# Four graph attention layers: row weights through a DRAM line, transposes for layer 0's sums, three of eight blocks in rounded parts

### Which function is being tuned?

```python
h1 = h @ a[:d]
h2 = h @ a[d:]
e = leaky_relu(h1 + h2.T, negative_slope=0.01)
attention = where(adj > 0, e, NEG_BIG)
attention = softmax(attention, axis=1)
x = layernorm(x + attention @ h)
```

### Which lines change?

Of every eight blocks of layer 0, five stay in float32 and three are split, in the order 0, 1, 5, 2, 3, 6, 4, 7 (5 to 7 split); the rings of split blocks go from 4 to 6 and of high and low parts from 2 to 3. The mask has two slots in layer 0 instead of four, so a piece also waits for the piece two before it. ScalarE's list of a part is put in another order. After the first superblock of layers 0, 2 and 3, ScalarE writes the 512 row weights to a line in DRAM, reads it back into all partitions and copies it to PSUM. Layer 0's sums are turned back by transposes.

```diff
-SPLITS0 = 4
-HALVES0 = 2
+SPLITS0 = 6
+HALVES0 = 3
+SLOTS0 = 2
+OCT = 8
+F8 = 5
+ORDER0 = [0, 1, 5, 2, 3, 6, 4, 7]
...
-        mask = sb("mask", [P, PARTS, TILES * PCOLS], U8)
+        mask = sb("mask", [P, SLOTS0, TILES * PCOLS], U8)
...
+        w_rows = sb("w_rows", [P, W], F32)
...
+        mask_b = sb("mask_b", [P, PARTS - SLOTS0, TILES * PCOLS], U8)
...
-        def is_split0(c, b):
-            return b == 1 and c % 2 == 1
+        def at0(c, b):
+            n = 2 * c + b
+            return OCT * (n // OCT) + ORDER0[n % OCT]
+        def is_split0(k):
+            return k % OCT >= F8
...
 def keep_piece(s, m, t):
...
-                if t == 0 and not (isinstance(s, int) and s == 0):
-
-                    act.wait_ge(split0_made, split0_count(s - 1, QUADS * (m + 1)))
-                    act.wait_ge(mask_saved[m], 16 * s)
+                if t == 0 and m >= SLOTS0:
+
+                    act.wait_ge(split0_made, split0_count(s, PS * (m - SLOTS0 + 1)))
+                    act.wait_ge(mask_saved[m - SLOTS0], 16 * (s + 1))
+                elif t == 0 and not (isinstance(s, int) and s == 0):
+
+                    act.wait_ge(split0_made, split0_count(s - 1, PS * (m + SLOTS0 + 1)))
+                    act.wait_ge(mask_saved[m + SLOTS0], 16 * s)
...
+            def line_w(l, s):
+
+                if l > 1:
+                    act.wait_ge(w_made, early_w(l) + (1 if isinstance(s, int) else 2))
+                with nc.allow_non_contiguous_dma(reason="512 numbers"):
+                    act.dma_start(w_line.rearrange("(t p) -> p t", p=P), wcol[:, bass.ds(TILES * s, TILES)])\
+                        .then_inc(w_lined, 16)
+
+            def lay_w(l, s):
+
+                n = line_count(l, s)
+                act.wait_ge(w_lined, 16 * n)
+                act.sem_inc(act_waited, 1)
+                act.wait_ge(w_spread, w_count(l, s))
+                act.dma_start(w_rows[:, :], w_line.rearrange("(a w) -> a w", a=1).broadcast_to([P, W])).then_inc(w_laid, 16)
+
+            def copy_w(l, s):
+
+                act.wait_ge(w_laid, 16 * line_count(l, s))
+                act.sem_inc(act_waited, 1)
+                nc.scalar.activation(w_sums(s), w_rows[:, :], ACT.Copy).then_inc(w_spread, 1)
...
 def superblock0(s, first, last):          # ScalarE; the old order stands above
...
+                    squash_next(3, 1)
+                    high_weights0(s, m, 1)
+                    if m == 0 and not first:
+                        keep_sums(0, s - 1)
+                    keep_next(0)
+                    high_weights0(s, m, 2)
+                    keep_next(1)
+                    squash_next(1)
+                    keep_next(2)
+                    high_weights0(s, m, 3)
+                    keep_next(3)
+                    high_weights0(s, m, 4)
+                    squash_next(2)
+                    high_weights0(s, m, 5)
+                    if not end or not last:
+                        high_weights0(s if not end else s + 1, (m + 1) % PARTS, 0)
                     if m == 0 and not last:
-                        high_diag(0, s + 1)
...
+                        exp_w(s + 1)
+                        line_w(0, s + 1)
+                    if m == 1 and not last:
+                        lay_w(0, s + 1)
                     if m == 1 and not first:
                         normalise(0, s - 1)
+                    if m == 2 and not last:
+                        copy_w(0, s + 1)
...
 def superblock(l, s, first, last):        # ScalarE, layers 2 and 3
...
-                    if c == 3 and not last:
-                        make_diag(l, s + 1)
+                    if not last and c in (3, 10, 18):
+                        {3: line_w, 10: lay_w, 18: copy_w}[c](l, s + 1)
...
                                           # TensorE
-                        if m == 2 and c == 5 and not last:
-                            spread_w(0, s + 1)
...
                 for t in range(TILES):
-                    last = pe.matmul(NAT[:, t, 0:VC], aggr[:, t * P:(t + 1) * P], Wnat[l][:, :],
-                                     start=t % 2 == 0, stop=True, skip_group_check=True)
+                    if l == 0:
+                        last = pe.transpose(NAT[:, t, 0:D], aggr[:, t * P:(t + 1) * P], ident[:, :])
+                    else:
+                        last = pe.matmul(NAT[:, t, 0:VC], aggr[:, t * P:(t + 1) * P], Wnat[l][:, :],
+                                         start=t % 2 == 0, stop=True, skip_group_check=True)
...
-                    if l > 1 and c == 6 and not last:
-                        spread_w(l, s + 1)
...
                                           # VectorE, the sums read back
                 for t in range(TILES):
-                    z = nc.vector.scalar_tensor_tensor(Z[:, t, :], got[:, t, 0:D], rinv[:, t:t + 1], G[:, t, :],
-                                                       ALU.mult, ALU.add)
+                    z = nc.vector.scalar_tensor_tensor(Z[:, t, 0:features], got[:, t, 0:features], rinv[:, t:t + 1],
+                                                       G[:, t, 0:features], ALU.mult, ALU.add)
+                if l == 0:
+                    z = nc.vector.tensor_copy(Z[:, :, DL], G[:, :, DL])
```

More of the change, by code:

```diff
@@ L14 @@
 RING = 8
-SPLITS0 = 4
-HALVES0 = 2
+SPLITS0 = 6
[4 more added lines that the diff above has]
+ORDER0 = [0, 1, 5, 2, 3, 6, 4, 7]
 QB = 4
 QUADS = PB // QB
+OCTS = PB // OCT
+S8 = OCT - F8
+PF = OCTS * F8
+PS = OCTS * S8
+THIRDS = [0, 3, 6, 8, 10]
+SIXTHS = [0, 2, 4, 5, 6]
 LAYERS = 4
@@ L77, in gat4 @@
         arows = {l: sb(f"arows{l}", [P, 2, D], F32) for l in (1, 2, 3)}
-        Wnat = {l: sb(f"Wnat{l}", [P, VC], F32) for l in range(LAYERS)}
+        Wnat = {l: sb(f"Wnat{l}", [P, VC], F32) for l in range(1, LAYERS)}
         bias_rows = {1: sb("bias1", [P, D], F32), 2: sb("bias2", [P, D], F32)}
@@ L130, in gat4 @@
             low0 = sb("low0", [P, HALVES0, W], F32R, stack)
-            y0 = sb("y0", [P, 3 * NB // QB, D], F32, stack)
-            y0_r = sb("y0_r", [P, NB // QB, 2, D], F32R, stack)
-            y0_raw = sb("y0_raw", [P, QUADS, D], F32, stack)
+            y0 = sb("y0", [P, PARTS * PF, D], F32, stack)
+            y0_r = sb("y0_r", [P, PARTS * PS, 2, D], F32R, stack)
+            y0_raw = sb("y0_raw", [P, PS, D], F32, stack)
             arows[0] = sb("arows0", [P, 2, D], F32, stack)
@@ L239, in gat4 @@
         diag_made = sem("diag_made")
+        w_lined = sem("w_lined")
+        w_laid = sem("w_laid")
         w_spread = sem("w_spread")
@@ L251, in gat4, with words_of, quads_of @@
         adj_v = adj.rearrange("(s p b) (m j) -> s b m p j", p=P, b=QB, m=PARTS)
-        words = mask[:, :, :].bitcast(I32)
+        def words_of(m):
+            return (mask[:, m, :] if m < SLOTS0 else mask_b[:, m - SLOTS0, :]).bitcast(I32)
+        def quads_of(l, m):
+            part = mask[:, m % SLOTS0, :] if l == 0 or m < SLOTS0 else mask_b[:, m - SLOTS0, :]
+            return part.rearrange("p (t c i b) -> p t c i b", t=TILES, c=QUADS, b=QB)
         turned = mask[:, :, :].rearrange("p m (t w) -> p m t w", t=TILES).bitcast(F32)
-        quads = mask[:, :, :].rearrange("p m (t c i b) -> p m t c i b", t=TILES, c=QUADS, b=QB)
         bytes32 = bytes_in[:, :, :].bitcast(F32)
@@ L286, in w_count, with line_count, split0_of, fulls_of @@
             return s_before[l] + s
-        def is_split0(c, b):
-            return b == 1 and c % 2 == 1
+        def line_count(l, s):
+            return HAS_S.index(l) * (S - 1) + s
+        def at0(c, b):
[3 more added lines that the diff above has]
+            return k % OCT >= F8
         def full0_of(m, k):
-            return 3 * (m * QUADS + k // QB) + k % QB
+            return m * PF + k // OCT * F8 + k % OCT
         def full0_count(s, f):
-            return s * 3 * PARTS * QUADS + f
-        def split0_of(m, c):
-            return m * QUADS + c // 2
+            return s * PARTS * PF + f
+        def split0_of(m, k):
+            return m * PS + k // OCT * S8 + k % OCT - F8
         def split0_count(s, n):
-            return s * PARTS * QUADS + n
+            return s * PARTS * PS + n
+        def fulls_of(j):
+            return [OCT * (i // F8) + i % F8 for i in range(THIRDS[j], THIRDS[j + 1])]
         def split_count(l, s, c):
@@ L373, in load_part @@
                 if l == 1 and isinstance(s, int):
-                    sp.wait_ge(split0_made, split0_count(S - 1, QUADS * (m + 1)))
+                    if m < SLOTS0:
+                        sp.wait_ge(mask_saved[m + SLOTS0], 16 * S)
+                        sp.wait_ge(split0_made, split0_count(S - 1, PS * (m + SLOTS0 + 1)))
+                    else:
+                        sp.wait_ge(full0_free, RING + full0_count(S, 0))
                 elif l == 1 or (l == 2 and isinstance(s, int)):
@@ L407, in norm, with low_w @@
                 nc.gpsimd.tensor_tensor(shift[:, :], minus[:, :], rstd[:, :], ALU.mult).then_inc(norm_ready, 1)
-            def low_w(n, columns):
```

(106 more changed lines are left out.)

64 lines of the change are left out of this document (20 added, 44 removed).

### Where does the old version spend its time?

The page is one execution under the profiler, slowest core; times in us unless marked ns, Lnnn a source line. Parts: engine busy times, 40 slices in busy tenths (PEclk is TensorE's granted clock), DMA queues, the critical chain, the costliest instruction groups (busy, mean ns, idle before and its releaser), DMA issues.

```text
span 3219.3 us, 47171 instructions
## 1 busy us (share of the span) xinstructions
PE 3142.4 (98%) x11295; PEld 1982.9 (62%) x11295; DVE 3017.8 (94%) x6607; ACT 1654.6 (51%) x2796; POOL 1849.0 (57%) x1538
## 2 busy tenths in 40 slices
PE   6999999999997999999899999999999999999998
PEld 4555555555554788888566666666655565656655
DVE  7989999999987999999999999999999999999998
ACT  6778778778774300001644444444464444444543
POOL 2333333433433311121887888888788778788876
PEclk9999999999998999999999999999999999999999
DMA  8888988888984344444122222222222222222220
GB/s 319 358 344 344 361 350 339 356 355 337 359 353 176 125 150 153 145 145 152 71 85 83 97 85 94 85 81 85 86 80 82 85 81 85 81 98 81 91 79 32
DMA packets 87377, 559.24 MB, mean 174 GB/s; under 512 B 10384, under 2 KB 11536, under 8 KB 21776
## 3 DMA queue, kind: packets, MB, share of 16 engines
q1 hardware_dynamic: 75840, 541.10, 44.0%
q10 hardware_dynamic: 11472, 17.44, 1.5%
HBM read 474.62 MB, written 71.30 MB: 170 GB/s over the span
## 4 chain that ended last, share of the span: by engine, by line
PE 67%; POOL 12%; issue 11%; DVE 8%; ACT 2%; DMA 0%; POOLq 0%; DVEq 0%; ACTq 0%
PE ps L970 20%; PE ps L1027 14%; PE ps L1033 13%; POOL split_lo L433 11%; PE ps L964 4%; PE ps L1042 4%; PE ps L1013 3%; PE ps L1043 3%; PE ps L851 3%; DVE split L1298 3%; DVE full L1298 2%; PE ps L940 2%; PE ps L1002 1%; DVE bits_r L1295 1%; DVE Z L1102 1%
## 5 line engine op out<-in xcount | busy, mean ns | idle before, releaser
L433 POOL TENSOR_TENSOR split_lo<-split,split_hi 128x512 fp32r<-128x512 f32 x1024 | 1290.2, 1292 | 285.4 <-ACT split_hi L790 280.5
L1298 DVE SCALAR_TENSOR_TENSOR full<-ps,ccol,mask 128x512 f32<-128x512 f32 x1792 | 1294.1, 740 | 31.1 <-PE ps L890 4.7
L1033 PE MATMUL ps<-full,y_full 128*128 128x512 f32 x2048 | 1049.0, 594 | 6.4 <-DVE full L1298 6.4
L790 ACT ACTIVATE split_hi<-split 128x512 fp32r<-128x512 f32 x1024 | 618.8, 628 | 690.7 <-DVE split L1298 671.5
L1298 DVE SCALAR_TENSOR_TENSOR split<-ps,ccol,mask 128x512 f32<-128x512 f32 x1280 | 944.2, 738 | 0.0
L1013 PE MATMUL ps<-split_lo,y_split_r 128*128 128x512 f32 x1024 | 789.1, 771 | 3.1 <-POOL split_lo L433 3.1
L970 PE MATMUL ps<-full,y 128*128 128x512 f32 x1536 | 762.3, 593 | 2.4 <-DVE full L1298 2.4
L451 POOL TENSOR_TENSOR low<-split,high 128x512 fp32r<-128x512 f32 x256 | 327.0, 1277 | 564.3 <-ACT high L735 564.3
L1027 PE MATMUL ps<-bits_r,y_r 128*128 128x512 f32 x2048 | 473.1, 392 | 8.7 <-POOL y_r L441 5.3
L1033 PEld LDWEIGHTS ps<-full,y_full 128*128 128x128 f32 x2048 | 382.3, 189 | 96.5 <-DVE full L1298 7.1
L1027 PEld LDWEIGHTS ps<-bits_r,y_r 128*128 128x128 f32 x2048 | 384.5, 189 | 90.9 <-POOL y_r L441 9.4
(11 more groups left out here) (142 smaller groups left out, 2462.2 us busy)
## 6 DMA issues: line engine op xcount, KB each, us to landing
adj_in<-in_adj_dram SPq DMA_DIRECT2D x256, 1024.0 KB, 8.4
mask<-mask_scratch SPq DMA_DIRECT2D x192, 1024.0 KB, 4.8
mask_scratch<-mask SPq DMA_DIRECT2D x64, 1024.0 KB, 4.3
X<-Xnew ACTq DMA_DIRECT2D x48, 256.0 KB, 4.2
X<-in_x_dram SPq DMA_DIRECT2D x4, 1024.0 KB, 11.6
out_dram<-Xnew ACTq DMA_DIRECT2D x16, 256.0 KB, 2.0
arows<-in_L_gnn_a_dram ACTq DMA_DIRECT2D x1, 128.0 KB, 5.9
W<-in_L_gnn_W_fc_dram ACTq DMA_DIRECT2D x1, 64.0 KB, 9.8
```

The lines of the kernel that those rows point to most:

```text
L433: nc.gpsimd.tensor_tensor(split_lo[:, c % RING, :], split[:, c % RING, :], split_hi[:, c % RING, :].bitcast(F32), ALU.subtract).then_inc(l ...
L790: nc.scalar.activation(split_hi[:, c % RING, :], split[:, c % RING, :], ACT.Copy)\
L1033: pe.matmul(to, y_full[:, c, :], full[:, c % RING, :], start=opens, stop=False, skip_group_check=True).then_inc(full_free, 1)
L1298: done = nc.vector.scalar_tensor_tensor(weights, rows.rearrange("p (t i) -> p t i", t=TILES), ccols[l % 2][:, bass.ds(PB * m + c * 2 + b, ...
```

### How fast was the old version?

| what | value |
|---|---|
| median of 3 runs | 3223.53 us (3223.38 to 3226.57) |
| profiled execution, its span | 3221.13 us, 3219.3 us |
| PE, DVE busy | 3142.4 us (98%), 3017.8 us (94%) |
| POOL, ACT busy | 1849.0 us (57%), 1654.6 us (51%) |
| `adj_in` loads | 256 of 1024.0 KB, 8.4 us from issue to landing |
| mask saves | 64 of 1024.0 KB, 4.3 us |

### Did it help?

Run time went up by 1.7%.

The changed kernel takes 3276.57 us (median of 4 runs, 3275.25 to 3279.16) against 3224.24 us before: a ratio of 1.0166, 95% interval 1.0153 to 1.018. It is slower by 52 us where 46 us less were forecast.

What follows compares the result with a forecast made beforehand. TensorE was taken to bound the kernel in the stretches of layers 0 and 3. Savings of 36 us in layer 0 and 14 us in layers 2 and 3, less about 4 us, gave 3178 us, range 3164 to 3202.

Steps and rivals of the forecast that it cites:

- TensorE's savings: Layer 0, per superblock: eight more rounded blocks save 1.4 us, transposes 0.45 us, dropped weight spread 0.46 us.
- the sum: Layer 0 saves 16 x 1.85 + 15 x 0.46 = 36 us, layers 2 and 3 14 us; 50 us together.
- the 4 us taken off: Deduction from 50 us: VectorE in layer 3 has only 5.50 of 300 us spare, ScalarE eight more casts.
- Layers 2 and 3: The row weights' spread leaves all superblocks but each layer's first: 30 x 0.46 = 14 us saved.
- Off the path: the weights' round trip through DRAM: The row weights' trip through DRAM, asked for half a superblock ahead, was put off the path, with no cost.
- VectorE's reserve in layer 0: Layer 0: VectorE stands behind TensorE, busy 182.23 of 200.00 us, so TensorE's savings show until VectorE or DMA takes over.
- The other side: Layer 0's transfers become the limit, share past 0.91; ScalarE stands 3 us per superblock, 3232 us; chance of slower 0.10.

Runs made afterwards that it cites:

- the kernel with the diagonals back in layer 0: Changed kernel, but layer 0's row weights again spread by diagonals and two matmuls of ones, line kept in layers 2 and 3: 3217.2 us, ratio 0.9983.

### Why was the prediction wrong?

Forecast were 3178 us, 46 us less than before, since TensorE bounded the kernel and the change takes work off it. Measured were 3276.57 us, 52 us more. The main cause is that layer 0 stopped being bound by TensorE. Two things in layer 0 did this. One is the row weights' line through DRAM, worth 45 us (3276.57 us with it, 3231.58 us with the line moved only once). The other is GpSimd's subtractions, 24 per superblock in place of 16, which hold up some of VectorE's operations on SBUF: with the line moved once and each subtraction cut from 512 columns to 16 the kernel took 3172.04 us, another 60 us less.

- **TensorE's savings: right in size.** Rounded blocks still cost 0.47 us for the high passes and a float32 block 0.86 us, and four transposes took 0.44 us where four matmuls had taken 0.89. With both burdens gone a superblock of layer 0 took 58.4 us against 60.7 before, 2.3 us less, as the sum had it, and the kernel was 50 us faster than the one before beside it (3172.04 against 3221.78 us); the 4 us taken off were not needed there. But a saving on TensorE shows only while TensorE is what the others wait for.
- **Layers 2 and 3: right in direction, a little small.** Leaving out the matmuls that spread the row weights was to save 14 us; they became shorter by 21.3 us in the two traces compared, by 15 to 24 us over all eight traces. The line is there too, beside a DMA share of only about 0.3. Where the gain beyond 14 us comes from was not tried.
- **"Off the path: the weights' round trip through DRAM": the first step that failed.** The weights did come in time for their own use; what I missed is what their write does to others. Its 512 pieces of four bytes took 12.5 us to land in layer 0 (median of the transfers between 200 and 1000 us). For some 7 us of that the transfers fell from over 400 to about 30 to 45 GB/s, a 1,024 KB transfer of `adj` took 11 to 13 us, and ScalarE's list, which runs in order, stood still in front of it with the casts behind. Put alone into the kernel before, the line cost 33 us (3255.68 against a median of 3222.6 us beside it). With the same bytes in 128 pieces of 16 the changed kernel took 3239.79 us. With the line written once but read back for every superblock it took 3241.25 us, with both done once 3231.58 us: 35 us for the four-byte writes, 10 us for the read back.
- **VectorE's reserve in layer 0: the second step that failed.** I saw 182 of 200 us busy, took VectorE's times as fixed, and left GpSimd, busy for 74 of 200, out of the account. With eight more subtractions per superblock GpSimd is busy for 107 us, and VectorE's comparison of 128 x 2048, which turns `adj` into bytes, rose from a mean of 1295 ns to 1709. With the line moved only once it took 1794 ns, GpSimd was busy for 114 and VectorE for 191 of 200 us, VectorE made up most of the chain that ended last, and a superblock took 62.1 us. The Trainium skill, in "SBUF — State Buffer", section "Who interferes with whom", states that a VectorE instruction with two SBUF inputs contends with a GpSimd instruction that reads SBUF, and that between one in a two-port mode and GpSimd whoever issues first holds the shared ports for its whole instruction while the other blocks. The trace agrees: 1814, 596 and 677 ns became 1225, 346 and 281 ns with the short subtraction, and the operation that makes the weights from rows in PSUM and the mask stayed at 739 and 743. The count alone does not explain it: between 200 and 960 us a comparison ran beside GpSimd for 0.14 us in the mean before, and for 1.2 us both in the changed kernel and with the line moved once. Whether the eight more subtractions or ScalarE's new order brought the two together was not tried.
- **The other side I had named: right place, wrong reason and size.** I gave slower a chance of 0.10, at 3232 us, by transfers that reach their limit as the share passes 0.91, with ScalarE standing 3 us per superblock for one. ScalarE did stand about that long (21.6 us between 400 and 800 us, 3.5 us per superblock of 65.6), but the loss, 52 us, was more than six times the 8 us named. With the line moved once and the subtraction cut to 16 columns the share was 0.92 at 364 GB/s, and TensorE had no idle time. In the changed kernel the share was 0.94 at 325 GB/s. Not the amount held it up, but the pieces; the four-byte writes stood in my sentence as one more load, without a price.
- **The first superblock.** It ended 8.1 us later than before (119.27 against 111.16 us). With the diagonals in place of the line it still ended at 118.42 us; with the line moved once at 119.33 us, and with the short subtraction besides at 114.12 us, so 5 of the 8 us belong to the subtractions. The other 3 us were not pursued.

What stays open is how much of the last 60 us came from low parts that were ready sooner and how much from VectorE's freed time. VectorE's busy time per superblock fell by 6.3 us (191.03 / 200 x 62.11 less 181.76 / 200 x 58.38), more than the 3.7 us that a superblock became shorter, so it can account for all of it. The trace with the line moved once speaks for VectorE: no piece of the chain that ended last between 200 and 1000 us is GpSimd's, and TensorE never stood idle ahead of a low pass (0.0 us between 400 and 800 us, against 17.5 us ahead of high passes). No run separates the two. Open too is why the kernel with the diagonals back in layer 0, which asks more of ScalarE and TensorE than the one with the line moved once, was faster (3217.2 against 3231.58 us): in both every comparison between 200 and 960 us began while a subtraction ran, yet it took 1565 ns against 1794, while a subtraction took 1424 ns against 1369 (400 to 800 us). Less of the waiting fell on VectorE; what set that was not tried.

### What carries over to other kernels?

Before a small transfer is called off the path, ask how many pieces it has and which queue it will stand beside: 2 KB in 512 pieces cost a stage with a DMA share of 0.87 more than the matmuls that it replaced. When work moves from TensorE to a split with a GpSimd step, count what VectorE does on SBUF at the same time: its busy share before (182 of 200 us here) is no measure of its reserve. And where a change joins several parts, price each by the engine that it burdens: here layers 2 and 3 won 21 us while layer 0 lost 75.

### What did the runs show of the hardware?

Writing 2 KB to DRAM in four-byte pieces took a median of 10.7 us to land over the whole kernel and never under 8.9 us; in 16-byte pieces 1.4 us, a factor of 7.6 for four times the pieces. While the small pieces were under way, the packets of the other queue took far longer: between 533 and 539 us of the changed kernel 42 packets filled 97.7% of 16 engines' 6 us, which is 2.2 us each, against 0.29 us between 506 and 521 us of the kernel before (785 packets, 93.9% of 16 x 15 us).

```profile
q1 hardware_dynamic: 42, 0.34, 97.7%
```

```profile
q1 hardware_dynamic: 785, 5.64, 93.9%
```

The Trainium skill, in "DMA: Bandwidth & Descriptors", section "Specifications", says that a transfer under 512 B makes the engine read, modify and write. The trace agrees that small writes are dear, but the pieces of 4 and of 16 bytes are both far below that size and their times differ by a factor of 7.6. Why they hold up the other queue no run here shows.

The holding up works both ways: a GpSimd subtraction of 16 columns that began at 502.88 us, 0.56 us into a comparison of VectorE, took 0.74 us, where one begun alone took 0.22 us. Not every VectorE operation on SBUF is touched: the batch norm statistics of 128 columns took 277 ns in the kernel before and 278 ns with the line moved once.

```profile
501.88 0.22 POOL L495 TENSOR_TENSOR low<-split,high 128x16 fp32r<-128x16 f32 x1 [2.73 <-ACT high L800]
502.32 1.23 DVE L1169 TENSOR_SCALAR bytes_in<-adj_in 128x2048 uint8<-128x2048 int32 x1 [1.79 <-ACT mask L594]
502.88 0.74 POOL L495 TENSOR_TENSOR low<-split,high 128x16 fp32r<-128x16 f32 x1 [0.78 <-ACT high L800]
```

A stall can cost more than its length. In the changed kernel TensorE stood idle for 2.47 us up to 490.60 us, waiting for a cast; from 492 to 494 us its granted clock was 0.50, the 1.2 GHz level, and it was back at 1.00 from 496 us. Two records of float32 matmuls took 1.71 us there, against 0.86 us at the full clock. Between 200 and 1000 us the mean over each 200 us was 0.97 to 0.99, where the run with the line once had 1.00.

```profile
490.60 0.73 PE L1038 MATMUL ps<-high,y_r 128*128 128x512 f32 x2 [2.47 <-ACT high L797]
```

```profile
492.72 1.71 PE ps L1044 x2
```

```profile
492.00:494.00 2.00, 2.00 (x5) 1.09 (x4) 2.00 (x3) 1.96 (x2) 2.00 (x1) 0.50 0.98 401
```
